# Unread identity products in TensorE's order at thirty expected waits

## The edit

`filled()` goes through TensorE's order with the expected times. Where the order expects TensorE to stand still for 0.95 us or more, later than 20 us after the weights `wf` are expected (32 us), a piece `warm` is put in. It multiplies the identity with itself, as often as 0.24 us goes into the expected wait less 0.5 us, and writes into the PSUM bank that was given back last and that no piece holds. Nobody reads the products. If the bank has a reader of its last content on record, `warm` waits for that, in place of the next piece that takes the bank.

```diff
+LONG, LEFT, PRODUCT = 0.95, 0.5, .24
+WARM = {}
+
+
+def filled(order, end):
+    out, given, holder, last = [], {}, {}, None
+    for e in order:
+        for piece in order[e]:
+            for x in banks(GIVES, piece):
+                given.setdefault(x, []).append(end[piece])
+    for piece in order["PE"]:
+        starts = end[piece] - HOP - PE_LEN[piece[0]]
+        if last and last > BEGINS["wf"] + 20. and starts - last >= LONG:
+            ended = [(max([at for at in given[x] if at <= last], default=0.), x) for x in "cbahuvgy"
+                     if holder.get(x, 0.) <= max([at for at in given[x] if at <= last], default=0.)]
+            if ended:
+                k = ("warm", len(WARM))
+                WARM[k[1]] = (max(ended, key=lambda b: last - b[0])[1], int((starts - last - LEFT) / PRODUCT))
+                out.append(k)
+        out.append(piece)
+        for x in banks(TAKES, piece):
+            holder[x] = starts
+        last = end[piece] - HOP
+    return dict(order, PE=out)
+
+
 ORDER, THOUGHT = place()
+ORDER = filled(ORDER, THOUGHT)
...
+            def warm(k):
+
+                token, many = WARM[k]
+                name, bank = dict(a=("pa", pa), b=("pb", pb), c=("pc", pc), y=("py", py), g=("pg0", pg[0]), h=("pg1", pg[1]),
+                                  u=("pu0", pu[0]), v=("pu1", pu[1]))[token]
+                if name in freed:
+                    pe.wait_ge(*freed.pop(name))
+                for _ in range(many):
+                    nc.tensor.matmul(bank[:, 0:P], ident, ident, start=True, stop=True)
...
-            mine = dict(s_logits=s_logits, s_count=s_count, s_wturn=s_wturn, s_b2=s_b2, s_xturn=s_xturn, s_gate=s_gate,
+            mine = dict(warm=warm, s_logits=s_logits, s_count=s_count, s_wturn=s_wturn, s_b2=s_b2, s_xturn=s_xturn, s_gate=s_gate,
```

## The computation

```python
def _moe_forward(x, W_router, W_gate, W_up, W_down):          # L0_ffn
    probs = softmax(einsum('bsd,ed->bse', x, W_router))
    gates, indices = top_k(probs, 2)                          # normalized to weights_e
    for each expert: acc += wt * ((silu(x @ wg.T) * (x @ wu.T)) @ wd.T)

def _L1_ffn_ref(x, Wg, W1, b1, W2, b2, W3, b3):
    weights, indices = _gate(x2, Wg)                          # 4 of 16, in 2 of 4 groups
    for e in range(E):
        we = sum(weights * (indices == e), axis=-1)
        h = silu(x2 @ W1[e].T + b1[e]) * (x2 @ W3[e].T + b3[e])
        y = y + (h @ W2[e].T + b2[e]) * we[:, None]

x = x + 0.5 * _L0_ffn_ref(_layernorm(x), ...)
x = x + _L0_attn_ref(_layernorm(x), ...)
x = x + 0.5 * _L0_ffn_ref(_layernorm(x), ...)
x = x + 0.5 * _L1_ffn_ref(_layernorm(x), ...)
x = x + _L1_attn_ref(_layernorm(x), ...)
x = x + 0.5 * _L1_ffn_ref(_layernorm(x), ...)
```

## Baseline

| | before |
|---|---|
| time, median of 3 runs | 914.87 us (914.33 to 916.84) |
| the profiled execution: its time | 913.36 us |
| the profiled execution: its span | 911.5 us |
| mean granted TensorE clock | 0.965 |
| PE (TensorE matmul) busy | 803.1 us, 88% |
| DVE (VectorE) busy | 618.8 us, 68% |
| ACT (ScalarE) busy | 385.5 us, 42% |
| POOL (GpSimd) busy | 352.5 us, 39% |
| chain that ended last | PE 65%, DVE 15%, issue 6%, POOL 5%, DMA 4% |

### One profiled run, no edit

How to read it: one execution, slowest core, us unless ns; L and a number is a source line. 1 busy time by engine, 2 the same in 40 slices (tenths; PEclk the granted TensorE clock), 3 DMA queues, 4 the chain that set the end, 5 groups by cost and what they waited for, 6 DMA issues and landing times.

```text
span 911.5 us, 16352 instructions
## 1 busy us (share of the span) xinstructions
PE 803.1 (88%) x5494; PEld 626.5 (69%) x5494; DVE 618.8 (68%) x1697; ACT 385.5 (42%) x673; POOL 352.5 (39%) x350
## 2 busy tenths in 40 slices
PE   3269998994989899999899999999889899998797
PEld 2159997794969798887466667666556688764464
DVE  5544447772876357634999787776996499887942
ACT  1024444441533345432345545455433376644432
POOL 2670034027501561323763232213168400067663
PEclk9999998997999989999899999999999799999999
DMA  9933121013201330321321211111111233143151
GB/s 317 351 105 116 54 64 47 13 35 119 62 13 41 98 98 20 120 81 61 89 83 36 77 43 59 51 45 35 36 59 44 63 92 91 48 136 107 49 176 57
DMA packets 77288, 75.02 MB, mean 82 GB/s; under 512 B 6836, under 2 KB 60372, under 8 KB 77208
## 3 DMA queue, kind: packets, MB, share of 16 engines
q1 hardware_dynamic: 64808, 58.02, 20.5%
q0 software_dynamic: 6144, 12.60, 4.8%
q10 hardware_dynamic: 6256, 3.36, 1.3%
HBM read 52.72 MB, written 21.23 MB: 81 GB/s over the span
## 4 chain that ended last, share of the span: by engine, by line
PE 65%; DVE 15%; issue 6%; POOL 5%; DMA 4%; ACT 3%; SPq 1%; DVEq 0%; ACTq 0%; POOLq 0%
PE pg L942 7%; PE pu L942 7%; PE py L970 7%; PE py L1032 6%; POOL sorted_x L1424 5%; PE pexp L1102 2%; PE pmax L1077 2%; PE pg L881 2%; PE pu L881 2%; PE pexp L1104 2%; PE pc L1117 2%; PE pmax L1079 2%; PE pg L883 2%; PE pg L882 2%; PE pu L883 2%
## 5 line engine op out<-in xcount | busy, mean ns | idle before, releaser
L1448 POOL TENSOR_TENSOR hid<-hid,wbc 128x512 f32<-128x512 f32 x96 | 123.4, 1290 | 208.5 <-DVE hid L1762 185.2
L1650 DVE TENSOR_TENSOR f_hid<-pu,f_gt 128x512 f32<-128x512 f32 x92 | 63.4, 689 | 101.3 <-PE pu L942 84.5
L1250 ACT ACTIVATE f_gt<-pg 128x512 f32<-128x512 f32 x92 | 55.0, 597 | 149.1 <-PE pg L942 149.0
L942 PE MATMUL pg<-xT,w_room 128*128 128x128 f32 x736 | 104.4, 288 | 2.7 <-ACT xT L1233 2.7
L970 PE MATMUL py<-wf,f_hid 128*128 x736 | 99.6, 279 | 7.7 <-DVE yb L1657 7.6
L942 PE MATMUL pu<-xT,w_room 128*128 128x128 f32 x736 | 101.8, 283 | 2.2 <-DVE f_hid L1650 1.7
L942 PEld LDWEIGHTS pg<-xT,w_room 128*128 128x128 f32 x736 | 96.4, 203 | 7.2 <-ACT xT L1233 4.2
L970 PEld LDWEIGHTS py<-wf,f_hid 128*128 128x128 f32 x736 | 91.7, 195 | 9.4 <-issue 8.7
L942 PEld LDWEIGHTS pu<-xT,w_room 128*128 128x128 f32 x736 | 93.8, 198 | 5.7 <-issue 5.0
L1435 POOL DMA_INDIRECT yk<-sorted_y,slots x64 | 62.8, 982 | 81.1 <-DMA sorted_y<-yb 63.4
L1424 POOL DMA_INDIRECT sorted_x<-n_tm,slots x64 | 65.3, 1021 | 57.9 <-DVE slots L1618 39.4
(11 more groups left out here) (309 smaller groups left out, 1672.0 us busy)
## 6 DMA issues: line engine op xcount, KB each, us to landing
wbc<-w_scr SPq DMA_DIRECT2D x96, 256.0 KB, 3.2
xb<-sorted_x SPq DMA_DIRECT2D x31, 256.0 KB, 3.1
wf<-in_wf SPq DMA_DIRECT2D x8, 768.0 KB, 11.3
sorted_y<-yb SPq DMA_DIRECT2D x20, 256.0 KB, 2.3
sorted_x<-mpad ACTq DMA_DIRECT2D x2, 1472.0 KB, 17.0
sorted_s<-yb SPq DMA_DIRECT2D x11, 256.0 KB, 2.3
w_in<-in_wg SPq DMA_DIRECT2D x4, 512.0 KB
sorted_x<-mpad SPq DMA_DIRECT2D x1, 1536.0 KB, 9.2
```

Source lines behind the costliest of these rows:

```text
L942: last = nc.tensor.matmul(bank[:, f * P:(f + 1) * P], wcur[:, n % 2, k, f * P:(f + 1) * P], of_block(n), start=True, stop=True)
L1250: nc.scalar.activation(f_gt[:, n % 2, :], pg[0][:, :], ACT.Silu).then_inc(f_silud, 1)
L1448: nc.gpsimd.tensor_tensor(hid[:, n % 4, :], hid[:, n % 4, :], wbc[:, n % 4, :], ALU.mult).then_inc(weighted, 1)
L1650: tt(f_hid[:, n % (FLAG + 1), :], pu[0][:, :], f_gt[:, n % 2, :], ALU.mult).then_inc(f_muld, 1)
```

## Measured

Faster: a run takes 0.81% less time than it did.

| | before | after |
|---|---|---|
| time, median of 6 runs each | 914.91 us (913.03 to 918.12) | 905.62 us (902.94 to 907.36) |
| ratio, 95% interval | | 0.9919 (0.9893 to 0.9945) |
| the profiled execution: time, span | 913.36, 911.5 us | 904.54, 902.7 us |
| mean granted TensorE clock | 0.965 | 0.991 |

The kernel became faster. By the clock, (1 - 0.991) x 902.7 / 0.5, some 16 us are left at 1.2 GHz, of 64.

A forecast was written before the change was run, and what follows sets the result against it. The prediction took TensorE, busy 88% of the span, to set the pace wherever it has work. Its terms summed as 914.9 - 12 - 3 + 8, about 908 us, range 898 to 919.

The forecast's parts named there:

- The long waits are surely there: TensorE's waits: two of three for sorted rows behind the filling's start, some 15 us; nine for a gate eviction, 11.0 us.
- 20 of the 64 us at the lower clock are idle and 44 hold work: TensorE's time at 1.2 GHz: 20 us idle, 44 us with work, which at full clock would take 22 us less.
- Four restarts give back 3 us each, 12 us: Restarts behind long waits for rows, where TensorE bounds the stretch: about 3 us back at each of four, 12 us.
- A third of the others' 10 us, 3 us: The other restarts, in stretches where VectorE is as busy: a third of their 10 us counted as gain, 3 us.
- Half of the 25 short fills stand in the way, 8 us: Short fills of two to four products where the real wait is missing or shorter: half delay TensorE 0.65 us each, 8 us.
- the sum of 7 us (12 + 3 - 8): Whole kernel: gains of 12 and 3 us less 8 us for short fills, from 914.9 to about 908 us.
- The other side, 922 us: Modelled waits misjudged: all 25 short fills and several us of long ones delay TensorE, clock gains 8 us; slower 0.24.

## Looking back

### Why the time fell, and where the prediction was right and wrong

**The main cause.** TensorE's granted clock falls from 1.00 to 0.50 while it waits (behind 10.81 us without work it was still at 0.50 for the next 7 us) and the first work behind the wait runs at that clock. The products that fill the waits keep it at 1.00, and the work behind the waits runs at full pace. Where TensorE bounds the kernel this is time: the stretch from 139 to 400 us went from 260.7 us (mean of seven traces without fills there) to 257.6 us (two with them), the one from 700 to 760 us from 59.6 us (eight traces) to 56.7 us (three). These are 3.1 and 2.9 us of the 7.4 us that the ratio 0.9919 (0.9893 to 0.9945) stands for. The length of the second stretch follows its granted clock in all eleven traces, whether the kernel has fills or not: 56.7 us at 1.00, 58.0 to 58.2 us at 0.97, 60.0 to 60.4 us at 0.91 or 0.92, 61.3 us at 0.89. By the time of the whole kernel, fills before 400 us alone gave a ratio of 0.9953 (0.9936 to 0.9971) and fills between 637 and 716 us alone 0.9968 (0.9942 to 0.9993), together 0.9921; all thirty pieces with their waits for banks but without products gave 0.9996 (0.9969 to 1.0023).

By the Trainium skill, page "TensorE: Matmul & The Clock Gate", section "HAM oscillation — how this bites in real kernels", matmuls that start again after a long wait for a transfer start at the lower clock. The traces agree: behind a wait of 10.81 us for rows, eight records took 2.08 us, and 1.16 us with the wait filled.

**"The long waits are surely there": right.** The schedule's model expected 10.81 us before the sorted rows that TensorE needs next at 212 us, and the trace before shows 10.81 us. The fill, 42 products, left 1.73 us of it. Nearly every short fill (twenty-four, of one to five products) found its wait as well: only four of the thirty stood in the way by over 0.4 us, at 58, 436, 441 and 653 us of the trace after. The last of them waited for its bank and began when the wait that it was to fill was over.

**"20 of the 64 us at the lower clock are idle and 44 hold work": right.** In the trace before, TensorE was busy for 47.3 us of them; in the trace after, for 13.4 us. Half of the difference is 17 us, and the prediction counted on 15 us of it. Only about 6 us arrived. So the step that failed is the one from the clock to the time: a microsecond at half clock was taken to cost half a microsecond of the kernel.

**"Four restarts give back 3 us each, 12 us": right at the restart, wrong for the kernel.** Two of the four waits were for sorted rows, the other two, of 3.4 and 4.2 us, for VectorE's `yb`. Behind the four waits the trace before has 5.5, 6.4, 3.4 and 7.2 us of work at the lower clock, half of it 11 us. In the trace after, the restarts at 142, 224, 268 and 320 us (times of before) gained 2.6, 2.7, 1.6 and 1.6 us, some 8.5 us; at the last one, where nine products left 2.35 us of the wait empty, the clock had fallen again and some 3 us of work ran at 0.50. Two things were missed. About 5 us of the gain are given back, most of it within 50 us of a restart, where TensorE now comes to a value before it is ready: from 225 to 400 us its waits for VectorE's `f_hid` grew from 0.4 to 2.9 us, and the two traces are 3.5 us apart over the stretch. And the clock doesn't fall at every such wait: the unchanged kernel ran from 138 to 150 us at 1.00 in one execution and at 0.72 in another. What arrives on average is 3.1 us.

**"A third of the others' 10 us, 3 us": the size right by luck, the places wrong.** The prediction spread it over restarts where VectorE is as busy. It was made at one place, 700 to 730 us, where VectorE is busy for 14 to 20 of 26 to 30 us and three short fills of 3 or 4 products keep the clock up. Where VectorE really sets the pace, near 440 us, a kernel with fills there took 29.86 us from 425 to 455 us, as without them (29.82 to 29.91), though its clock rose to 1.00: a clock that isn't on the path is worth nothing.

**"Half of the 25 short fills stand in the way, 8 us": wrong.** Four fills stood in the way, and little of that reached the end. Near 655 us TensorE lost 1.6 us, but from 636 to 700 us it took 64.3 us with the fills and 64.0 to 66.0 us in the seven traces with none. The 0.7 us lost near 58 us aren't the fill's: from 50 to 70 us the traces with the fill took 15.5 to 16.9 us, those without 16.2 to 17.1 us. Near 440 us VectorE bounds the stretch while all fills are there. With only some of them it does cost: from 425 to 455 us, 30.8 us with the one long fill and 31.2 us with the four short ones, against 29.9 us; 0.3 and 1.0 us of that are left at 500 us. So all thirty together cost nothing that can be told from the scatter. The kernel with the short fills alone was faster, 0.9921 (0.9901 to 0.9940), not slower.

So the sum of 7 us (12 + 3 - 8) met the measured 7.4 us by luck, by two errors that cancel: a gain of 12 us that was 3.1, and a cost of 8 us that was nearly nothing. The stretches themselves give 3.1 + 2.9, some 6 us, inside the interval of 5 to 10.

**The other side, 922 us:** it would have needed fills of microseconds where no wait is. The modelled waits fit, so it didn't come about. Its own terms, 25 times 0.65 us less 8 us, come to 923 us before anything is added for the long fills.

**What stays open.** Three kernels with part of the fills gained more than their stretches show. The six long fills alone measured 0.9902 (0.9877 to 0.9926) with four runs, 9.0 us, where the stretch from 139 to 400 us, at 258.2 us, shows 2.4. The twenty-four short ones, also with four runs, measured 7.2 us, where 139 to 400 us shows 1.4, 700 to 760 us 2.9, and 425 to 500 us a loss of 1.0. Eight fills where VectorE sets the pace measured 0.9954 (0.9935 to 0.9973), 4.2 us, where their stretches show nothing. The kernel before against itself gave an interval of 0.9975 to 1.0042, so an offset of 3 us between two samples can be chance; it isn't shown to be. One stretch may hold part of it: from 800 to 820 us the four traces of the unchanged kernel took 18.5 to 22.1 us, 20.6 on average, and the seven other kernels 18.5 us each, the one without products among them, which gained nothing by its ratio. There the clock fell near 812 us in the trace before and in two of the three further traces of it, and in none of the other kernels, some of which have no fill ahead of it for over 300 us. It is worth 1.4 to 3.6 us, and whether the change has a part in it wasn't settled.

### What to carry to other kernels

A wait of TensorE can have a second price behind it, the work that runs at half clock. Read it from the granted clock in windows of 2 us, count it only where TensorE, not the engine that it feeds, bounds the stretch, and ask what TensorE will wait for next when it comes earlier: here that took back more than half. Products that nobody reads can fill a wait at almost no cost, as here, if the schedule's model places them and leaves a margin of half a microsecond. Size such an effect over several traces of the same stretch: the clock falls at other places in each execution, and one pair of traces here showed 2.8 us that were nobody's.

### What the hardware showed unexpectedly

The unchanged kernel's mean granted clock ran from 0.962 to 0.971 and its profiled span from 903.8 to 913.2 us, as wide as the gain itself. The lower clock also came with hardly a wait ahead of it: in the trace before, from 528 to 530 us,

```profile
528.00:530.00 2.00, 2.00 (x8) 1.74 (x7) 0.76 (x2) 0.00 (x0) 0.00 (x0) 0.50 0.32 107
```

TensorE is busy throughout, at 0.50, and in five of eleven traces it was at full clock there, which made the stretch 1.6 us shorter. By the Trainium skill, page "TensorE: Matmul & The Clock Gate", section "🔬 Part 1: The HAM clock gate (the "warmup" mystery)", the number of matmuls at the lower clock differs between runs of one kernel; the three traces of the unchanged kernel agree, with (1 - 0.971) x 903.8 / 0.5 = 52 us at the lower clock in one and 69 us in another.
